# Flamingo layer: the softmax maxima as bias of four exps, unread TensorE products in the attention phase, and an earlier bias input

## The diff under test

EX becomes four exps, one per head over 77 columns, each with the head's negated maximum as its bias; VectorE's subtraction is gone. `keep_warm` issues products of the identity (read as bf16, 256 columns) into the `down` bank, which nothing reads; 16 stand ahead of the wait for K, 20 behind K's transposes, and ahead of each TensorE stage until the first `DN` as many as `kept_warm` gets from 0.7 of the gap that the scheduler's model sees there, at most 24. `xattn_b` (33 partitions in place of 128) and the mask are loaded first and have a semaphore of their own; the two gates have another. The scheduler's weights and some of its assumed durations differ, so the order of all stages may.

```diff
--- before.py
+++ after.py
@@ -61,8 +61,8 @@
 
 
 
-PACES, LATENCY, PATIENCE = (1900, 2100, 4500, 200, 7500), 280, 100
-URGENT = {'W': -10700, 'G': -4300, 'D': 14000, 'B': -4500, 'S': -2300, 'Z': -3000, 'X': 4500, 'H': 11200, 'A': -6000, 'E': 1500, 'Q': 3000}
+PACES, LATENCY, PATIENCE = (900, 2200, 5900, 4900, 200), 280, 100
+URGENT = {'W': -18600, 'G': -10900, 'D': 25100, 'B': -18600, 'S': 2000, 'Z': -11300, 'X': 2900, 'H': 15000, 'A': -77200, 'E': 35200, 'Q': -1400, 'L': 11300, 'Y': 10500, 'P': 32300}
 
 
 
@@ -211,16 +211,16 @@
         put("LN", t, "DVE", 1000, ("XD", t), ("Q", t - 2))
         put("LP", t, "Pool", 950, ("LN", t))
         put("Q", t, "Act", 620, ("LP", t), ("QT", t - 1))
-        put("QT", t, "PE", 600, ("Q", t), ("SC", 2 * t - 1))
+        put("QT", t, "PE", 520, ("Q", t), ("SC", 2 * t - 1))
         put("QC", t, "Act", 480, ("QT", t))
         for u in (2 * t, 2 * t + 1):
-            put("SC", u, "PE", 1300, ("QC", t), ("Y", u - 2), ("B", 0))
-            put("SM", u, "DVE", 980, ("SC", u))
-            put("EX", u, "Act", 430, ("SM", u))
+            put("SC", u, "PE", 950, ("QC", t), ("Y", u - 2), ("B", 0))
+            put("SM", u, "DVE", 490, ("SC", u))
+            put("EX", u, "Act", 1150, ("SM", u))
             put("RS", u, "DVE", 1080, ("EX", u), ("PT", u - 2))
-            put("PT", u, "PE", 490, ("RS", u))
+            put("PT", u, "PE", 400, ("RS", u))
             put("PC", u, "Act", 500, ("PT", u))
-            put("PV", u, "PE", 1200, ("PC", u), ("V", 0))
+            put("PV", u, "PE", 880, ("PC", u), ("V", 0))
             put("Y", u, "DVE", 410, ("PV", u))
         put("Z", t, "DVE", 1000, ("Y", 2 * t + 1))
         put("XP", t, "Pool", 950, ("Z", t))
@@ -230,7 +230,7 @@
         put("XR", t, "Act", act(512), ("XU", t), ("XG", t - 1))
         put("XQ", t, "DVE", code_steps(512), ("XR", t))
         put("XG", t, "Pool", pool(512), ("XQ", t))
-        put("XT", t, "PE", 650, ("XG", t))
+        put("XT", t, "PE", 500, ("XG", t))
         put("XH", t, "Act", 600, ("XT", t))
         put("XL", t, "DVE", dve(512), ("XH", t))
 
@@ -286,6 +286,11 @@
 
 
 TABLE, TABLE_LOAD = {"EX": "exp", "SI": "silu"}, 1290
+KEEP, KEEP_NS, KEEP_MOST, KEEP_COLS = 0.7, 110, 24, 256
 
 
 def make_order(tiles):
@@ -345,6 +350,22 @@
     return [s for _, _, s in sorted(order)]
 
 
+def kept_warm(order, tiles):
+    stages = stages_of(tiles)
+    free, end, counts = {"SP": FIRST_ISSUES, "PE": 6000}, {}, {}
+    for s in order:
+        engine, ns, before = stages[s]
+        start = max([free.get(engine, 0)] + [end[b] + (LATENCY if stages[b][0] != engine else 60) for b in before])
+        if s[0] == "DN":
+            break
+        if engine == "PE":
+            counts[s] = min(int(KEEP * (start - free["PE"]) / KEEP_NS), KEEP_MOST)
+        free[engine] = start + ns
+        end[s] = free[engine] + ARRIVAL.get(s[0], 0)
+    return counts
 def flamingo_layer(nc, x, ctx_kv, mask, g_xattn, g_ffn, xattn_b, w_by_rows, w_by_chunks, out):
     S, D = x.shape
     KEYS = ctx_kv.shape[0]
@@ -380,6 +401,7 @@
 
     ORDER = make_order(T)
     HT_SLOT, HT_AFTER = hT_slots()
+    KEPT = kept_warm(ORDER, T)
 
 
     TURNS = [("K", 0)] + [stage for stage in ORDER if stage[0] in TURN_READ]
@@ -452,6 +474,7 @@
         att = bank("att", 2)
         down = bank("down")
 
+        gates_loaded = sem("gates_loaded")
         consts_loaded, k_loaded, v_loaded = sem("consts_loaded"), sem("k_loaded"), sem("v_loaded")
         zeroed, ident_made, bias_made, tanh_made = sem("zeroed"), sem("ident_made"), sem("bias_made"), sem("tanh_made")
         kT_made, v_scaled = sem("kT_made"), sem("v_scaled")
@@ -713,9 +736,11 @@
                 act.activation(gapped_code(code, buf.shape[1]), cut, ACT.Copy, scale=CODE * PAST
                                ).then_inc(made, 1)
 
+            act.dma_start(scalars[0:REST + 1, 2:3], xattn_b[None, :].broadcast_to([REST + 1, 1])
+                          ).then_inc(consts_loaded, 16)
             act.dma_start(mask_i, mask[None, :].broadcast_to([REST + 1, KEYS])).then_inc(consts_loaded, 16)
-            for n, src in ((2, xattn_b), (0, g_xattn), (1, g_ffn)):
-                act.dma_start(scalars[:, n:n + 1], src[None, :].broadcast_to([P, 1])).then_inc(consts_loaded, 16)
+            for n, src in enumerate((g_xattn, g_ffn)):
+                act.dma_start(scalars[:, n:n + 1], src[None, :].broadcast_to([P, 1])).then_inc(gates_loaded, 16)
             act.wait_ge(zeroed, 1)
             act.wait_ge(turn_filled, 1)
             for half in (0, 1):
@@ -745,12 +770,14 @@
                     act.activation(qT[:].rearrange("p k n -> p (k n)"), turn_bank(TURN["QT", n]),
                                    ACT.Copy).then_inc(qT_made, 1)
                 elif stage == "EX":
-                    logits = att[:, n % 2, 0:HALF_KEYS]
-                    act.wait_ge(maxima_made, 2 * n + 2)
-                    act.activation(logits, logits, ACT.Exp).then_inc(exp_made, 1)
+                    act.wait_ge(maxima_made, n + 1)
+                    for hd in range(HALF):
+                        logits = att[:, n % 2, hd * KEYS:(hd + 1) * KEYS]
+                        top = HALF * (n % 2) + hd
+                        act.activation(logits, logits, ACT.Exp, bias=negmax[:, top:top + 1]).then_inc(exp_made, 1)
                 elif stage == "PC":
                     if n == 0:
-                        act.wait_ge(consts_loaded, 64)
+                        act.wait_ge(gates_loaded, 32)
                         act.activation(tanhs[:], scalars[:, 0:2], ACT.Tanh).then_inc(tanh_made, 1)
                         act.wait_ge(v_loaded, 16 * len(VALUE_PIECES))
                         act.wait_ge(tanh_made, 1)
@@ -852,7 +879,7 @@
             for stage, n in ORDER:
                 if stage == "B":
 
-                    dve.wait_ge(consts_loaded, 64)
+                    dve.wait_ge(consts_loaded, 32)
                     dve.tensor_scalar(bias, mask_i, -1.0, 1.0, ALU.mult, ALU.add).then_inc(bias_made, 1)
                     dve.wait_ge(bias_made, 1)
                     dve.tensor_scalar(bias, bias, MASKED, scalars[0:REST + 1, 2:3], ALU.mult, ALU.add
@@ -876,12 +903,10 @@
                     tops, logits = negmax[:, HALF * (n % 2):HALF * (n % 2 + 1)], of_keys(att[:, n % 2, 0:HALF_KEYS])
                     dve.wait_ge(logits_ps, n + 1)
                     dve.tensor_reduce(tops, logits, AX.X, ALU.max, negate=True).then_inc(maxima_made, 1)
-                    dve.wait_ge(maxima_made, 2 * n + 1)
-                    dve.tensor_tensor(logits, logits, for_keys(tops), ALU.add).then_inc(maxima_made, 1)
                 elif stage == "RS":
                     heads = slice(HALF * (n % 2), HALF * (n % 2 + 1))
                     powers = of_keys(att[:, n % 2, 0:HALF_KEYS])
-                    dve.wait_ge(exp_made, n + 1)
+                    dve.wait_ge(exp_made, HALF * (n + 1))
                     dve.tensor_reduce(rowsum[:, heads], powers, AX.X, ALU.add).then_inc(rs_made, 1)
                     dve.wait_ge(rs_made, 2 * n + 1)
                     dve.reciprocal(rs[:, heads], rowsum[:, heads]).then_inc(rs_made, 1)
@@ -973,15 +998,24 @@
                     last = pe.transpose(turn_bank(turn)[:, k * P:(k + 1) * P], piece, ident[:])
                 last.then_inc(turn_filled, 1)
 
+            def keep_warm(count):
+                bits = ident[:].bitcast(BF16)
+                for _ in range(count):
+                    pe.matmul(down[:, 0, 0:KEEP_COLS], bits[:, 0:P], bits[:, 0:KEEP_COLS], start=True, stop=True)
             pe.wait_ge(ident_made, 2)
+            keep_warm(16)
             pe.wait_ge(k_loaded, 16)
             for p in range(PAIRS):
                 last = pe.transpose(turn_bank(0)[:, p * KEYS:(p + 1) * KEYS], k_in[:, p * P:(p + 1) * P],
                                     ident[0:KEYS, 0:KEYS])
             last.then_inc(turn_filled, 1)
+            keep_warm(20)
             pe.wait_ge(kT_made, 2)
 
             for stage, n in ORDER:
+                keep_warm(KEPT.get((stage, n), 0))
                 if stage == "QT":
                     pe.wait_ge(q_made, n + 1)
                     transposes(TURN[stage, n], [q[:, k * P:(k + 1) * P] for k in range(KD)])
```

## The program it belongs to

```python
def _L0_xattn_ref(memory, query, seq_mask, b):      # 8 heads, depth 64, 77 keys
    Q = _split_heads(query, H) * depth ** (-0.5)
    k_mem, v_mem = jnp.split(memory, 2, axis=2)
    K, V = _split_heads(k_mem, H), _split_heads(v_mem, H)
    logits = jnp.einsum('bhqd,bhkd->bhqk', Q, K) + b[0]
    logits = logits + -1e+30 * (1.0 - mask)
    weights = jax.nn.softmax(logits, axis=-1)
    out = jnp.einsum('bhqk,bhkd->bhqd', weights, V)
...
def _L0_ffn_ref(x, w_gate, w_up, w_down):           # 512 -> 1408 -> 512
    # fp4_linear: x and w rounded in blocks of 16 to the FP4 grid, then x @ w.T
    gate, y = fp4_linear(x, w_gate), fp4_linear(x, w_up)
    return fp4_linear(jax.nn.silu(gate) * y, w_down)
...
x = x + jnp.tanh(g_xattn[0]) * _L0_xattn_ref(ctx_2048, _layernorm(x, axis=-1), mask_BxS2_ik0, L0_xattn_b)
x = x + jnp.tanh(g_ffn[0]) * _L0_ffn_ref(_layernorm(x, axis=-1), ...)
```

## Where the time went without the edit

| what | value |
|---|---|
| time, median of 3 runs (range) | 297.1 us (296.75 to 297.4) |
| the profiled execution's own time | 297.71 us |
| span of its slowest core, core 4 | 295.9 us (the cores: 289.5 to 295.9 us) |
| busy: TensorE, VectorE, GpSimd, ScalarE | 265.7, 200.6, 194.7, 126.7 us |
| chain of waits: TensorE, VectorE, DMA | 73%, 11%, 9% of the span |
| exp of one half tile (128x308) in the first 110 us | 14 times, mean 417 ns |

### One profiled run, no edit

How to read it: one execution, slowest core, us unless ns; L and a number is a source line. 1 busy time by engine, 2 the same in 40 slices (tenths; PEclk the granted TensorE clock), 3 DMA queues, 4 the chain that set the end, 5 groups by cost and what they waited for, 6 DMA issues and landing times.

```text
span 295.9 us, 4033 instructions; the slowest of 8 cores (289.5 to 295.9 us)
## 1 busy us (share of the span) xinstructions
PE 265.7 (90%) x1252; PEld 221.1 (75%) x1252; DVE 200.6 (68%) x521; ACT 126.7 (43%) x222; POOL 194.7 (66%) x188
## 2 busy tenths in 40 slices
PE   1366789796998999999999999999999999999985
PEld 0246577685885888888888888888888888888964
DVE  1486889889879979889681996667534445554643
ACT  2252446465564756965254354334434213221210
POOL 6024498969749989969879799979897323231210
PEclk9999999996898799999999999999999999999999
DMA  4546515502355553400538352643500000000112
GB/s 124 169 142 226 183 29 179 168 0 71 110 130 139 166 142 86 162 3 10 183 112 240 97 136 75 180 122 101 167 1 2 1 0 0 2 0 37 73 71 106
DMA packets 16497, 29.19 MB, mean 99 GB/s; under 512 B 7439, under 2 KB 7695, under 8 KB 16476
## 3 DMA queue, kind: packets, MB, share of 16 engines
q1 hardware_dynamic: 16000, 28.93, 32.9%
q10 hardware_dynamic: 476, 0.01, 0.1%
HBM read 25.76 MB, written 3.18 MB: 98 GB/s over the span
## 4 chain that ended last, share of the span: by engine, by line
PE 73%; DVE 11%; DMA 9%; POOL 2%; issue 2%; SPq 1%; ACT 1%; ACTq 0%; POOLq 0%
PE gu L1029 13%; PE gu L1031 13%; PE gu L1030 13%; PE down L1053 7%; PE down L1055 6%; PE down L1054 6%; PE tr L973 6%; PE att L998 4%; DMA columns<-g_ffn 3%; PE att L1011 3%; DMA x<-x 2%; DMA w_spread<-spread 2%; DVE w_scales L817 2%; PE att L995 2%; DVE codes L833 1%
## 5 line engine op out<-in xcount | busy, mean ns | idle before, releaser
L1029 PE MATMUL gu<-wgu_hi,xT_hi 128*128 128x512 f32 (+1 forms) x192 | 74.4, 388 | 0.0
L1031 PE MATMUL gu<-wgu_hi,xT_lo 128*128 128x512 f32 (+1 forms) x192 | 72.2, 376 | 0.0
L1030 PE MATMUL gu<-wgu_lo,xT_hi 128*128 128x512 f32 (+1 forms) x192 | 72.0, 375 | 0.0
L653 POOL TENSOR_TENSOR h<-h,scales 128x512 f32<-128x512 f32 (+2 forms) x27 | 24.4, 903 | 38.3 <-DVE scales L826 38.3
L691 POOL TENSOR_TENSOR w_in<-codes,w_spread 128x1024 f32<-128x1024 f16 (+1 forms) x18 | 40.1, 2230 | 5.9 <-DVE codes L833 5.8
L686 POOL TENSOR_TENSOR w_in<-w_in,w_spread 128x1024 f32<-128x1024 f32 (+1 forms) x18 | 34.4, 1912 | 14.3 <-DMA w_spread<-spread 14.2
L796 ACT ACTIVATE h<-gu 128x256 f32<-128x256 f32 (+1 forms) x48 | 17.3, 365 | 57.8 <-PE gu L1031 53.2
L1031 PEld LDWEIGHTS gu<-wgu_hi,xT_lo 128*128 128x128 f32 x192 | 36.5, 190 | 6.8
L1029 PEld LDWEIGHTS gu<-wgu_hi,xT_hi 128*128 128x128 f32 x192 | 36.8, 191 | 5.9
L1030 PEld LDWEIGHTS gu<-wgu_lo,xT_hi 128*128 128x128 f32 x192 | 36.7, 191 | 6.0
L935 DVE TENSOR_TENSOR h<-gu,h 128x256 f32<-128x256 f32 (+1 forms) x48 | 18.6, 392 | 30.5 <-ACT h L796 30.4
(11 more groups left out here) (87 smaller groups left out, 471.1 us busy)
## 6 DMA issues: line engine op xcount, KB each, us to landing
w_rows<-w_by_rows SPq DMA_DIRECT2D x15, 512.0 KB, 4.4
w_in<-w_by_chunks SPq DMA_DIRECT2D x15, 512.0 KB, 4.7
w_spread<-spread SPq DMA_DIRECT2D x6, 512.0 KB, 5.4
w_spread<-spread SPq DMA_DIRECT2D x10, 256.0 KB, 4.1
x<-x SPq DMA_DIRECT2D x8, 256.0 KB, 6.1
out<-x SPq DMA_DIRECT2D x8, 256.0 KB, 2.0
spread<-w_scales SPq DMA_DIRECT2D x30, 32.0 KB
w_rows<-w_by_rows SPq DMA_DIRECT2D x3, 256.0 KB, 3.1
```

The lines of the kernel that those rows point to most:

```text
L653: pool.tensor_tensor(blocks(buf), blocks(src[:, 0:n]), of_blocks(of[:, 0:n // BLOCK]), ALU.mult).then_inc(done, 1)
L1029: pe.matmul(dst, xT_hi[:, t, k, :], hi, start=(k == 0), stop=False)
L1030: pe.matmul(dst, xT_hi[:, t, k, :], lo, start=False, stop=False)
L1031: last = pe.matmul(dst, xT_lo[:, t, k, :], hi, start=False, stop=(k == KD - 1))
```

## Forecast, written ahead of the run

Ahead of TensorE's gapless stretch from about 100 us, VectorE and a TensorE at its lower clock level were taken to bind. Loads 4 + subtraction 7 + products 4 - 3 against = 12 us, so 285 us, between 277 and 294.

## Timing with the edit

New time over old: 0.968, so faster.

The changed kernel takes 287.9 us (median; 286.06 to 288.42) against 297.1 us: ratio 0.968, 95% interval 0.966 to 0.971, so 9.2 us less. So differences of profiled spans come out somewhat larger than those of the medians.

A forecast was written before the change was run, and what follows sets the result against it.

The forecast's parts named there:

- The term for the products: Attention, ahead of TensorE's full stretch: unread products hold the upper clock level, nearly halving TensorE's steps; 4 us, in shorter handovers.
- The forecast that the level rises: Attention: the unread products should hold TensorE's upper clock level throughout, which nearly halves its steps.
- The term against: Some 3 us lost: unread products delay ready work, and the new order may let VectorE or GpSimd wait for weights.
- The term for the subtraction: VectorE loses 0.49 us per half tile, 14 of 16 in the first 110 us: 7 us gained; ScalarE can pay.
- The term for the loads: Kernel start: VectorE waits for two small loads, not four; 4 us of its 6.46 us idle wait go.
- The row on the clock: Ahead of the full stretch: TensorE's lower clock level, one 512-column product 0.43 us at 99 us, 0.24 us at 107 us.
- The strongest case against: Unread products leave the level unchanged and block ready work, the new order starves GpSimd: about 302 us; chance of slower 0.08.

## Afterwards

### Why the forecast of 285 us was near, and where its terms missed

The measured 287.9 us lies within the range that was given (277 to 294 us), and the gain, 9.2 us of the 12 us forecast, came with what was named: the stretch in which TensorE has no gaps begins earlier, at 72 us instead of 93 us. Three of the four terms had the wrong size, one of them the wrong sign, and the errors made up for each other; that the sum came so near is luck.

The step that failed is the sum itself: it takes each part as worth the same whatever the others do. Taking the parts out of the changed kernel one at a time cost 3.1 us (early loads), 2.5 us (four exps without subtraction), 8.1 us (unread products) and 4.3 us (new order), 18.0 us in all, twice the whole gain.

**The main cause is the pair of unread products and new order.** With the four exps and the early loads in place, the four cases are (ratio to the kernel before, 95% interval):

| | no unread products | unread products |
|---|---|---|
| old order of stages | 0.9879 (0.9833 to 0.9925) | 0.9829 (0.9774 to 0.9884) |
| new order of stages | 0.9956 (0.9919 to 0.9994) | 0.9684 (0.9657 to 0.9711) |

In the new order the products are worth 0.9956 - 0.9684 = 2.7%, 8.1 us; in the old order 0.5%, 1.5 us, and there the two intervals overlap. The two differences are 2.2% apart, more than the intervals allow for noise. With the products the new order is worth 1.45%, 4.3 us; without them it seems to cost some 0.8%, but there the intervals overlap a little. Four exps and early loads bring 1.2%, 3.6 us, by themselves. From the kernel before to the changed one along this way: 3.6 us for exps and loads, 1.5 us for products, 4.3 us for the order; the sum is the 9.4 us of the ratio.

TensorE's account of these four kernels, and of the one before, tells where the pair has its gain (us, one profiled execution each; the rest is the busy time without the unread products, and overlaps at their edges are counted with these):

| | span | idle | unread products | rest |
|---|---|---|---|---|
| kernel before | 295.9 | 30.2 | 0 | 265.7 |
| exps and loads, old order | 293.3 | 28.7 | 0 | 264.6 |
| the same with unread products | 289.0 | 23.8 | 26.3 | 238.9 |
| exps and loads, new order | 292.5 | 29.5 | 0 | 263.0 |
| the same with unread products (the change) | 283.9 | 15.6 | 31.3 | 237.0 |

```profile
span 293.3 us, 4065 instructions; the slowest of 8 cores (287.7 to 293.3 us)
PE 264.6 (90%) x1252; PEld 219.3 (75%) x1252; DVE 194.2 (66%) x505; ACT 134.4 (46%) x270; POOL 194.9 (66%) x188
...
span 289.0 us, 4403 instructions; the slowest of 8 cores (283.1 to 289.0 us)
PE 265.2 (92%) x1422; PEld 218.4 (76%) x1422; DVE 193.5 (67%) x505; ACT 133.9 (46%) x270; POOL 194.6 (67%) x188
...
span 292.5 us, 4063 instructions; the slowest of 8 cores (286.8 to 292.5 us)
PE 263.0 (90%) x1252; PEld 219.5 (75%) x1252; DVE 194.0 (66%) x505; ACT 131.7 (45%) x268; POOL 194.9 (67%) x188
```

In either order the read products get some 26 us shorter, and the unread ones take that much or more. What makes the gain is the idle time: it falls by 13.9 us in the new order and by 4.9 us in the old one. The account also shows that the start of the full stretch does not give the end by itself. In the new order without unread products TensorE has no gap of note from 79 us until near the end, 14 us earlier than in the kernel before, but the kernel gains only 1.3 us: its idle time was almost as long as before (29.5 for 30.2 us), so more work was left.

The waits fit this. From 40 to 60 us VectorE was busy 19.08 us of 20 us in the changed kernel, 15.39 us with the products taken out, and 15.48 us with the old order put back. Without the products most half tiles' four score products took 1.39 us instead of 0.79 us up to 75 us, and VectorE waited 11.4 us for TensorE between 20 and 80 us, against 3.9 us. With the old order they did take 0.79 us, and the products cut VectorE's waits for TensorE from 6.2 to 0.3 us; but it waited for ScalarE's exps instead (4.3 us from 20 to 80 us, 2.5 us without the products) and for a load of x (3.1 us). The new order was made with shorter TensorE durations (0.95 us for a half tile's scores instead of 1.30 us), with durations that suit the four exps, and with other weights at once, and it carries 219 unread products for the old order's 170; which of these makes it fit was not tried.

**The term for the products (4 us) fitted neither order.** They are worth 8.1 us in the new order, 1.5 us in the old one, and 1.0 us when they are added to the kernel before with nothing else, where the interval reaches no gain. The forecast's reason was "but there VectorE binds, so I count only 4 us, in shorter handovers". That suits the old order: in the kernel before, VectorE waited only 3.5 us for TensorE from 20 to 80 us. It failed for the new order, where 11.4 us of VectorE's time hung on TensorE's long products. The forecast that the level rises was right.

**The term against (3 us, for products in the way and a new order that may bring waits) had the wrong sign for the order.** Putting the old order back cost 4.3 us, so with the products the order gave instead of taking. The unread products did take 31.3 us of TensorE's time, but without them, in the same order, TensorE was idle for 13.9 us more and its other products took 26.0 us more.

**The term for the subtraction (7 us) was too large.** With it and the single exp put back the kernel lost 2.5 us. Less work on VectorE, which the forecast took to bind, does not shorten the passage of a half tile here: 0.49 us of VectorE and one exp of 0.417 us (0.91 us) give way to four exps, and those take 0.93 to 0.95 us where a half tile's four stand alone in ScalarE's timeline; two half tiles in a row took 1.81 us.

```profile
12.58 1.81 ACT L777 ACTIVATE att<-att,columns 128x77 f32<-128x77 f32 x8 [2.77 <-DVE columns L905]
...
25.72 0.94 ACT L777 ACTIVATE att<-att,columns 128x77 f32<-128x77 f32 x4
...
37.16 0.95 ACT L777 ACTIVATE att<-att,columns 128x77 f32<-128x77 f32 x4 [1.34 <-DVE columns L905]
```

Those rows are the changed kernel's ScalarE: start, time from first to last end, instruction, idle time before it. So the gain is only VectorE's time, and only where VectorE is the one that others wait for; that the rest is lost that way is argued from these rows, not isolated. The page "ScalarE: Activation LUTs" of the Trainium skill, section "What ACT_TABLE_LOAD costs", gives 280 ns + 0.833 ns a column for an activation with such a bias and an overlap of 93 ns between neighbours; an estimate from that is 1.10 us for four of 77 columns, where this trace has 0.93 to 0.95 us.

**The term for the loads (4 us) was nearly right.** With the old loads put back the kernel lost 3.1 us. In the changed kernel VectorE starts on the bias 6.6 us earlier than before and gives back 2.77 us of that waiting for weight rows.

**The row on the clock was not the one it was taken for.** The forecast quoted one gate-up product at 0.43 us at 99 us for a lower level ahead of the full stretch. In the kernel before, four score products took 1.39 us up to 62 us and 0.79 us at 66 us and from 77 to 92 us; between those eight products of the weighted sum took 1.97 us at 71 us (1.00 us in the changed kernel at 75 us), and the granted clock reads 0.50 from 70 to 75 us. So TensorE first rose between 62 and 66 us, fell back for some microseconds, and 99 us lies in another short fall, which follows the wait of 1.00 us. The reading that TensorE is slow in attention held for 10 of the 16 half tiles; the row for it was chance. The forecast also said that the granted clock reads 1.00 on both sides of the step. Its rows have 1.00 for 30 to 40 us and 0.99 for 100 to 110 us; the stretch that holds the product at 99 us reads 0.50.

```profile
70.00:75.00 5.00, 4.36 (x20) 3.77 (x19) 4.86 (x14) 1.88 (x4) 4.52 (x4) 0.50 0.36 105
...
98.00:100.00 2.00, 2.00 (x7) 1.52 (x6) 1.62 (x5) 1.98 (x2) 2.00 (x2) 0.50 0.88 321
```

The strongest case against was that the products leave the level as it is and stand in front of ready work while the new order starves GpSimd. The level did rise, and GpSimd was busier from 40 to 60 us than before (19.10 for 17.89 us of 20 us). How long ready work stood behind unread products was not measured by itself.

```profile
40.00:60.00 20.00, 17.23 (x67) 14.47 (x67) 17.35 (x46) 10.54 (x18) 17.89 (x22) 1.00 0.46 139
```

These three rows are the kernel before: start and end, length, then TensorE, weight loads, VectorE, ScalarE and GpSimd busy, granted clock, DMA.

### What to carry to other kernels

Where TensorE works in short bursts between other engines, read the length of one and the same product along the trace: if it halves late in the kernel, products that nobody reads can raise the level from early on. They are not free: here they took 31.3 us, and were paid for by 26.0 us less in the products that are read and 13.9 us less idle time. Then schedule again: here the products alone gave 0.3%, with an interval that reaches nothing, and in the kernel with four exps, early loads and an order made for the shorter durations 2.7%. An operation moved off the busiest engine need not be worth its duration: here the path through the other engine grew by as much, and 2.5 us came of the 7 us forecast.

### What the runs showed of the hardware that was not expected

The granted clock of a stretch does not always tell the level. In the changed kernel without the products it reads 0.50 from 40 to 60 us, and four score products took 1.39 us; in the kernel before it reads 1.00 over the same stretch, and they took 1.39 us as well (43 us). The length of the product is the safer sign: 1.39 us is the lower of TensorE's two levels (1.2 GHz), 0.79 us the upper (2.4 GHz). The Trainium skill, "TensorE: Matmul & The Clock Gate", section "Part 1: The HAM clock gate (the "warmup" mystery)", says that half rate is the state of rest, that activity releases it, and that recorded events of the gate can be unreliable. This case agrees: 10 of 16 half tiles had their score products at the lower level without the unread products and one with them, and the readings 0.50 and 1.00 stand beside the same 1.39 us.

After a wait of 3.68 us from 18.9 to 22.6 us the changed kernel's four score products were back at 1.40 us, though they had taken 0.79 us at 10 us; the unread products counted from the scheduler's model had not covered that gap.
